# Cross attention of a DiT block: value products in one block, ones by DMA, row maxima moved by transposes, norm values in PSUM

## What was changed

PV_PARTS becomes one part of six tiles, at head 4u + 6 for unit u. The ones are rounded once by ScalarE (76 values on two rows) and repeated into `k_stack` by one DMA. VectorE splits the four maxima of a unit in token layout into `neg_parts`, whose first 96 columns are zero; four transposes put them on rows 96 and 97 of a PSUM bank, and one ScalarE copy places them in `q_stack`. The work tiles of the three normalisations of x are slices of PSUM banks. Semaphores are renamed to match.

```diff
...
 SUMS = (0, 2)
-PV_PARTS = ((0, 1), (2, 3), (4,), (5,))
+PV_PARTS = (tuple(range(CT)),)
...
     splits = {25: ("cproj", 0), 26: ("cproj", 1), 27: (0, 0), 28: (0, 1), 30: (1, 0), 31: (1, 1)}
-    parts = {HPF * (u + 1) + 1 + i: [(u, i)] for u in range(UNITS - 2) for i in range(len(PV_PARTS))}
-    parts.update({HEADS - 3: [(UNITS - 2, 0)], HEADS - 2: [(UNITS - 2, 1), (UNITS - 2, 2)], HEADS - 1: [(UNITS - 2, 3)]})
+    parts = {HPF * (u + 1) + 2: u for u in range(UNITS - 1)}
...
         fill(2 if h < -1 else 4)
-        now = parts.get(h, [])
-        last_parts = [u for u, i in now if i == len(PV_PARTS) - 1]
-        s += [("PVc", u, i) for u, i in now if i > 0] + [("PV", u) for u in last_parts]
+        last_parts = [parts[h]] if h in parts else []
+        s += [x for u in last_parts for x in (("PVc", u, 0), ("PV", u))]
         turn = [("NT", (h + LEAD) // HPF - 1)] if (h + LEAD) % HPF == 0 and 0 < h + LEAD <= HEADS else []
...
             s += turn
-        s += [("PVc", u, i) for u, i in now if i == 0]
         s += [("PVhi", u) for u in last_parts] + back.get(h, []) + later.get(h, [])
...
     u = UNITS - 1
-    s += [("PVlo", u - 1), ("PVc", u, 0), ("PVc", u, 1), ("PVc", u, 2), ("PVc", u, 3), ("PV", u), ("PVhi", u),
+    s += [("PVc", u, 0), ("PV", u), ("PVhi", u),
           ("PVlo", u), ("cproj", 2), ("cproj", 3)]
...
     dve.wait_ge(sem, before)
-    dve.scalar_tensor_tensor(out=work, in0=guess, scalar=-0.5, in1=guess, op0=ALU.mult, op1=ALU.mult).then_inc(sem, 1)
+    dve.tensor_tensor(work, var_eps, guess, ALU.mult).then_inc(sem, 1)
     dve.wait_ge(sem, before + 1)
-    dve.tensor_tensor(work, work, var_eps, ALU.mult).then_inc(sem, 1)
+    dve.scalar_tensor_tensor(out=work, in0=work, scalar=-0.5, in1=guess, op0=ALU.mult, op1=ALU.mult).then_inc(sem, 1)
     dve.wait_ge(sem, before + 2)
...
     bias, ident = sb("bias", [P, BIAS_COLS]), sb("identity", [P, P])
+    ones_r = sb("ones_r", [ROWS - STACK, ONES_RUN], F32R)
     cond, silu = sb("cond", [P, FC, B]), sb("silu", [P, FC, HD])
...
     stats_x, mean_var_x = sb("stats_x", [N, 3, B, 6]), sb("mean_var_x", [N, 3, B, 2])
-    var_eps_x, half_bits_x = sb("var_eps_x", [N, B]), sb("half_bits_x", [N, B], I32)
-    rstd_x, work_x = sb("rstd_x", [N, 3, B]), sb("work_x", [N, B])
+    rstd_x = sb("rstd_x", [N, 3, B])
     stats_c, mean_var_c = sb("stats_c", [P, CT, 6]), sb("mean_var_c", [P, CT, 2])
...
                        ("ca_raw", [P, 2, N], F32), ("ca_lo", [P, FC, T], F32R),
-                       ("neg_top", [N, HEADS], F32), ("nt_hi", [HPF, 2, N], F32R), ("nt_lo", [HPF, 2, N], F32R)]))
-    neg_top, nt_hi, nt_lo = (mem[n] for n in ("neg_top", "nt_hi", "nt_lo"))
+                       ("neg_top", [N, HEADS], F32), ("neg_parts", [N, 2, STACK + 2 * HPF], F32)]))
+    neg_top, neg_parts = mem["neg_top"], mem["neg_parts"]
     recip_c, ca_raw, ca_lo, sums = (mem[n] for n in ("recip_c", "ca_raw", "ca_lo", "sums"))
...
                 sp.wait_ge(sm["sv_mm"], B)
+                sp.wait_ge(sm["ones_rounded"], 1)
+                runs = NH * S // ONES_RUN
+                sp.dma_start(k_stack[STACK:ROWS].bitcast(F32).rearrange("p h s -> p (h s)").rearrange("p (a r) -> p a r", a=runs),
+                             ones_r[:].bitcast(F32).unsqueeze(1).to_broadcast([ROWS - STACK, runs, ONES_RUN])
+                             ).then_inc(ones_landed, 16)
             if bt == 1:
...
                                      dram["q_parts"][part, rows].rearrange("(h d) t -> d h t", d=HD)).then_inc(q_landed[half], 16)
-            elif step[0] == "NT":
-                u = step[1]
-                bt, f = divmod(u, FC)
-                sp.wait_ge(sm["nt_lo_done"], u + 1)
-                for i, part in enumerate((nt_hi, nt_lo)):
-                    sp.dma_start(q_stack[STACK + i:STACK + i + 1, HPF * f:HPF * f + HPF, cols(bt)].bitcast(F32),
-                                 part[:, u % 2, :].bitcast(F32)).then_inc(nt_landed[u % 2], 16)
             elif step[0] == "final":
...
                 u, = arg
-                pe.wait_ge(sm["neg_done"], HPF * (u + 1))
+                pe.wait_ge(sm["neg_lo_done"], u + 1)
                 if u == 0:
+                    pe.wait_ge(sm["neg_cleared"], 1)
                     freed(LAST_OF["gap", NT_BANK])
                 else:
-                    pe.wait_ge(sm["nt_lo_done"], u)
+                    pe.wait_ge(sm["nt_placed"], u)
                     freed(PIECE_BEFORE[step])
-                pe.transpose(bank[0:HPF, NT_BANK, 0:N], neg_top[:, HPF * u:HPF * u + HPF], ident[0:N, 0:N]
-                             ).then_inc(sm["nt_mm"], 1)
+                for j in range(HPF):
+                    mm = pe.transpose(bank[0:ROWS, NT_BANK, j * N:(j + 1) * N], neg_parts[:, u % 2, 2 * j:2 * j + ROWS], ident[0:N, 0:N])
+                mm.then_inc(sm["nt_mm"], 1)
             elif kind == "TS":
...
                 if h % HPF == 0:
-                    pe.wait_ge(nt_landed[h // HPF % 2], 32 * (h // HPF // 2 + 1))
+                    pe.wait_ge(sm["nt_placed"], h // HPF + 1)
                 if h == 0:
                     pe.wait_ge(sm["cleared"], 2)
-                    pe.wait_ge(sm["pool_set"], 3)
+                    pe.wait_ge(ones_landed, 16)
                     freed(LAST_OF["lead", TS_BANK])
...
         act.activation(silu[:, :, 0:B], cond[:], ACT.Silu).then_inc(sm["silu_done"], 1)
+        act.wait_ge(sm["zeroed"], 2)
+        act.activation(ones_r[:], ones[0:ROWS - STACK, 0:1].to_broadcast([ROWS - STACK, ONES_RUN]), ACT.Copy
+                       ).then_inc(sm["ones_rounded"], 1)
         for step in PLAN:
...
                 u, = arg
+                bt, f = divmod(u, FC)
                 act.wait_ge(sm["nt_mm"], u + 1)
-                if u >= 2:
-                    act.wait_ge(nt_landed[u % 2], 32 * (u // 2))
-                act.activation(nt_hi[:, u % 2, :], bank[0:HPF, NT_BANK, 0:N], ACT.Copy).then_inc(sm["nt_hi_done"], 1)
+                act.activation(q_stack[STACK:ROWS, HPF * f:HPF * f + HPF, cols(bt)],
+                               bank[STACK:ROWS, NT_BANK, 0:HPF * N].rearrange("p (j t) -> p j t", j=HPF), ACT.Copy
+                               ).then_inc(sm["nt_placed"], 1)
             elif kind == "TS":
...
+        def scratch(bk, rows, n):
+            at = [bank[0:rows, bk, SCRATCH_AT + i * n:SCRATCH_AT + (i + 1) * n] for i in range(3)]
+            return at[0], at[1].bitcast(I32), at[2]
+
         def token_norm(i, src, dst, before):
...
             dve.wait_ge(sm["mv_x"], B * i + B)
-            rsqrt_seed(dve, sm["rstd_x_done"], RSQRT_STEPS * i, mean_var_x[:, i], var_eps_x[:], half_bits_x[:], rstd_x[:, i])
+            var_eps, half_bits, work = scratch(LN_BANKS[i], N, B)
+            rsqrt_seed(dve, sm["rstd_x_done"], RSQRT_STEPS * i, mean_var_x[:, i], var_eps, half_bits, rstd_x[:, i])
             for r in range(NEWTON_ROUNDS):
-                rsqrt_round(dve, sm["rstd_x_done"], RSQRT_STEPS * i, r, var_eps_x[:], rstd_x[:, i], work_x[:])
+                rsqrt_round(dve, sm["rstd_x_done"], RSQRT_STEPS * i, r, var_eps, rstd_x[:, i], work)
             dve.wait_ge(sm["rstd_x_done"], RSQRT_STEPS * (i + 1))
...
                 dve.wait_ge(sm["m_mm"], h + 1)
+                if h == 0:
+                    dve.memset(neg_parts[:, :, 0:STACK], 0.0).then_inc(sm["neg_cleared"], 1)
                 dve.tensor_reduce(neg_top[:, h:h + 1], bank[0:N, M_BANKS[h % 2]:M_BANKS[h % 2] + 2, 0:HALF], AX.XY, ALU.max, negate=True
                                   ).then_inc(sm["neg_done"], 1)
-            elif kind == "NT":
-                u, = arg
-                dve.wait_ge(sm["nt_hi_done"], u + 1)
-                dve.tensor_tensor(nt_lo[:, u % 2, :], bank[0:HPF, NT_BANK, 0:N], nt_hi[:, u % 2, :].bitcast(F32), ALU.subtract
-                                  ).then_inc(sm["nt_lo_done"], 1)
+                if h % HPF == HPF - 1:
+                    u = h // HPF
+                    four = neg_top[:, HPF * u:HPF * u + HPF]
+                    dve.wait_ge(sm["neg_done"], h + 1)
+                    if u >= 2:
+                        dve.wait_ge(sm["nt_mm"], u - 1)
+                    pair = neg_parts[:, u % 2, STACK:].rearrange("p (j i) -> p j i", i=2)
+                    dve.tensor_copy(pair[:, :, 0].bitcast(F32R), four).then_inc(sm["neg_hi_done"], 1)
+                    dve.wait_ge(sm["neg_hi_done"], u + 1)
+                    dve.tensor_tensor(pair[:, :, 1], four, pair[:, :, 0], ALU.subtract
+                                      ).then_inc(sm["neg_lo_done"], 1)
             elif kind == "PV":
...
                 add_gated_bias(0, 2, "proj")
-            elif kind == "pt" and arg[0] == 0:
-                pool.wait_ge(sm["qk_mm"], 2 * FC)
-                pool.wait_ge(sm["sv_mm"], B)
-                pool.wait_ge(sm["w_lo_pool"], NTH[("split", "k", 1)])
-                pool.memset(k_stack[STACK:ROWS].bitcast(F32), 1.0).then_inc(sm["pool_set"], 2)
-                pool.wait_ge(sm["pool_set"], 3)
```

(17 more changed lines are left out.)

## The computation

```python
# per core: x (2, 100, 512), context (2, 722, 512), 16 heads of 32
shift_a, scale_a, gate_a, shift_m, scale_m, gate_m = split(silu(c) @ W_mod + b_mod, 6)
q, k, v = split(modulate(_ln(x), shift_a, scale_a) @ W_qkv + b_qkv, 3)
x = x + gate_a * (softmax(q @ k.T * scale) @ v @ W_proj + b_proj)       # self attention
q_c = _ln(x) @ W_qc + b_qc
k_c, v_c = split(_ln(context) @ W_kvc + b_kvc, 2)
x = x + softmax(q_c @ k_c.T * scale) @ v_c @ W_cproj + b_cproj          # cross attention
h = gelu(modulate(_ln(x), shift_m, scale_m) @ W_mlp1 + b_mlp1)          # 512 -> 2048 -> 512
x = x + gate_m * (h @ W_mlp2 + b_mlp2)
```

## The kernel as it stood

| | |
|---|---|
| time, median of 3 runs | 315.52 us (311.89 to 320.84) |
| the profiled execution, its own time | 311.65 us |
| its span (slowest core, core 1) | 309.9 us; the cores 303.2 to 309.9 |
| mean granted clock of core 1 | 0.828 |
| busy PE / DVE / ACT / POOL | 269.5 / 157.2 / 111.3 / 90.1 us |
| TS (L738), 192 products | 38.9 us busy, mean 360 ns |
| value products (L757), 384 records | 20.5 us busy, mean 354 ns |
| maxima on DVE (L1141), 32 | 28.9 us busy, mean 909 ns |
| granted clock 155 to 175 us, 185 to 245 us | 1.00, 0.50 |

### Its profile

How to read it: one execution, slowest core, us unless ns; L and a number is a source line. 1 busy time by engine, 2 the same in 40 slices (tenths; PEclk the granted TensorE clock), 3 DMA queues, 4 the chain that set the end, 5 groups by cost and what they waited for, 6 DMA issues and landing times.

```text
span 309.9 us, 5194 instructions; the slowest of 8 cores (303.2 to 309.9 us)
## 1 busy us (share of the span) xinstructions
PE 269.5 (87%) x2018; PEld 232.9 (75%) x2018; DVE 157.2 (51%) x355; ACT 111.3 (36%) x243; POOL 90.1 (29%) x98
## 2 busy tenths in 40 slices
PE   0069999998799999999899999999999952999993
PEld 0057777587799997999787776877889841899993
DVE  2487100568634358333646642544461478587745
ACT  1052325231332341322235332323462252488630
POOL 0041021447000000000008844434574293255600
PEclk9999999999655799999999855555555596699999
DMA  7999977000576656039467995642130349100001
GB/s 168 277 370 343 315 237 265 21 2 0 160 177 143 179 159 142 2 110 262 162 196 177 219 202 167 141 141 77 60 138 2 126 155 354 45 2 0 2 0 54
DMA packets 15822, 44.56 MB, mean 144 GB/s; under 512 B 1966, under 2 KB 5166, under 8 KB 14006
## 3 DMA queue, kind: packets, MB, share of 16 engines
q1 hardware_dynamic: 15798, 44.23, 48.6%
HBM read 37.05 MB, written 7.14 MB: 143 GB/s over the span
## 4 chain that ended last, share of the span: by engine, by line
PE 74%; DMA 12%; DVE 9%; SPq 2%; ACT 2%; issue 1%; DVEq 0%; ACTq 0%
PE bank L738 10%; PE bank L275 8%; DMA mod_raw<-in_w_chunks_dram 6%; PE bank L757 5%; PE bank L713 4%; DMA k_stack<-scratch_k_parts 4%; PE bank L561 4%; PE bank L828 4%; PE bank L282 4%; PE bank L575 3%; PE bank L563 3%; PE bank L562 3%; PE bank L577 3%; PE bank L576 3%; DMA scratch_k_parts<-k_lo 3%; PE bank L657 2%
## 5 line engine op out<-in xcount | busy, mean ns | idle before, releaser
L1269 POOL TENSOR_TENSOR sums<-probs 128x300 f32<-128x300 f32 x32 | 27.5, 859 | 123.1 <-DMA scratch_k_parts<-k_lo 87.5
L1141 DVE TENSOR_REDUCE neg_top<-bank 100x1 f32<-100x724 f32 x32 | 28.9, 909 | 29.4 <-PE bank L713 29.3
L940 ACT ACTIVATE probs<-bank 128x300 f32<-128x300 f32 x64 | 25.9, 420 | 49.0 <-PE bank L738 47.7
L738 PEld LDWEIGHTS bank<-q_stack,k_stack 98*128 98x128 f32 x192 | 36.0, 274 | 6.5 <-issue 4.8
L738 PE MATMUL bank<-q_stack,k_stack 98*128 98x100 f32 x192 | 38.9, 360 | 0.7 <-DMA q_stack<-nt_lo 0.6
L1244 POOL TENSOR_TENSOR mlp_lo<-mlp_raw,mlp_hi 128x512 fp32r<-128x512 f32 x18 | 23.3, 1328 | 17.3 <-ACT mlp_hi L849 17.3
L1067 DVE SCALAR_TENSOR_TENSOR k_lo<-bank,bias,k_hi 128x362 fp32r<-128x362 f32 (+1 forms) x16 | 9.5, 593 | 32.2 <-ACT k_hi L876 32.2
L575 PE MATMUL bank<-c_hi,wk_hi 128*128 128x362 f32 (+1 forms) x64 | 25.0, 390 | 0.0
L548 PE MATMUL bank<-identity,c_raw 128*128 128x128 f32 (+1 forms) x48 | 8.0, 326 | 18.0 <-DVE c_raw L1018 17.5
L713 PE MATMUL bank<-k_stack,q_stack 96*100 96x362 f32 x64 | 22.0, 434 | 1.9 <-DVE neg_top L1141 1.5
L576 PE MATMUL bank<-c_lo,wk_hi 128*128 128x362 f32 (+1 forms) x64 | 23.6, 369 | 0.0
(11 more groups left out here) (144 smaller groups left out, 556.9 us busy)
## 6 DMA issues: line engine op xcount, KB each, us to landing
k_stack<-scratch_k_parts SPq DMA_DIRECT2D x24, 361.0 KB, 5.7
mlp_raw<-in_w_mlp_dram SPq DMA_DIRECT2D x16, 512.0 KB, 5.6
mod_raw<-in_w_chunks_dram SPq DMA_DIRECT2D x6, 1024.0 KB, 18.0
scratch_k_parts<-k_hi SPq DMA_DIRECT2D x8, 361.0 KB, 4.0
scratch_k_parts<-k_lo SPq DMA_DIRECT2D x8, 361.0 KB, 5.2
c_raw<-in_ctx_dram SPq DMA_DIRECT2D x10, 256.0 KB, 5.6
q_stack<-scratch_q_parts SPq DMA_DIRECT2D x6, 200.0 KB, 5.2
wv_raw<-in_w_chunks_dram SPq DMA_DIRECT2D x1, 1024.0 KB, 13.6
```

Source lines behind the costliest of these rows:

```text
L738: mm = pe.matmul(bank[0:n, TS_BANK + t // 3, (t % 3) * N:(t % 3 + 1) * N], k_stack[:, head, at_t:at_t + n], q_stack[:, head, cols(bt)], st ...
L1141: dve.tensor_reduce(neg_top[:, h:h + 1], bank[0:N, M_BANKS[h % 2]:M_BANKS[h % 2] + 2, 0:HALF], AX.XY, ALU.max, negate=True).then_inc(sm["n ...
```

## Timing with the edit

Change in run time: -6.0%.

The changed kernel takes 290.63 us (median of 4 runs, 288.74 to 292.65). The kernel before, run beside it, takes 313.7 us (median of 4). The ratio is 0.9399, with a 95% interval of 0.9229 to 0.9569: about 6% faster, more than twice what was forecast.

The account below looks back on a forecast made before the run. The prediction took the chain of waits as the bound, with cross attention bound by PE at half clock. Memset 3, norm values 4 and cross attention 1 sum to 8 us (2.5%), giving 307.5 us, range 302 to 314.

Parts of the forecast that it names:

- the block of value products: Cross attention, PE at half clock: one block saves about 1.3 us a unit; 6.5 less 1 us, before the transposes.
- The memset: POOL's memset of the ones holds VectorE's add 4.89 us, PE then waits 2.9 us; ones by DMA take off 3 us.
- The norm values: Before the last normalisation result, four VectorE operations of 1.2 us wait for POOL in SBUF; PSUM operands save about 4.1 us.
- The transposes for the maxima: Cross attention: three more transposes a unit at about 0.2 us each, 24 costing 4.8 us against the block's gain.
- The strongest way to the other side: Fewer idle gaps drop the clock to half earlier, over 15 to 20 us, costing some 15 us: 323 us; slower 0.05.

Follow-up runs that it names:

- the two thinned kernels: The changed kernel without the value products of context tiles 1 and 3, once in four blocks (298.61 us), once in one block (293.35 and 297.22 us).

## Looking back

### Why the prediction was wrong

The prediction was 307.5 us with a range of 302 to 314; the kernel took 290.63 us. The direction was right, and the size was missed by a factor of more than two. Two measures are used below beside the time. The mean span is the average of the spans of the eight cores; it fell from 305.8 to 283.4 us, by 22.4 us. The half-clock time is how long a core was granted the lower of TensorE's two levels of clock, 1.2 in place of 2.4 GHz; on average over the cores it fell from 92.1 to 49.0 us.

**The main cause of the measured gain is the clock, above all in cross attention, and it was not in the sum.** The prediction took cross attention as it stood, at a granted clock of 0.50 from 185 to 245 us, and priced the block of value products at that level: 1.3 us a unit for joined products and three switches fewer, less the transposes, 1 us in all. This is the step that failed. In the profiled executions cross attention, counted from the first transposed scores to the last sum products, fell by 11.0 us on the average core, from 85.6 to 74.6 us, and its half-clock time from 64.7 to 38.9 us. With the value products of four heads in one block, the granted clock came back to 1.00 in stretches, 20 times on the eight cores between 160 and 226 us, against once before. With four blocks again in the changed kernel, and nothing else undone, it came back twice, cross attention took 85.0 us, and the mean span was 10.4 us longer; with the block alone in the kernel before it came back 19 times, cross attention took 75.5 us, and the mean span was 9.4 us shorter. The block accounts for 20.0 of the 43.1 us of half-clock time that went.

How much of this is clock, and how much the order itself, can be estimated from cores of one kernel, which run the same program and differ in their clock. In the changed kernel cross attention took 70.1 us on the core with 23.9 us at half clock, and 82.2 us on the one with 61.4 us; with four blocks 71.2 us at 22.7 us, and 91.0 us at 75.7 us. That is 0.32 to 0.37 us for each us at half clock. So of the 10.4 us between four blocks and one, the 19.5 us of half-clock time less are worth 6 to 7 us, and 3 to 4 us are joined products and fewer switches, for which the prediction had 5.5 us. Over the whole kernel the 43.1 us are worth 14 to 16 of the 22.4 us.

Why the block brings the clock back is shown in part. The rises come during it or just behind it: 19 of 20 began 1.6 to 3.8 us after its start, and so did all 19 in the kernel before with the block alone. With a third of the value products left out and still one block, the clock came back 13 times, and cross attention, with less to do, took 76.7 us. So the clock comes back with the long run of products in four column strips; it is not that the rest of the unit is free of them. The Trainium skill, "TensorE: Matmul & The Clock Gate", section "What's actually happening", states that the throttled state is the default and that activity releases it. The trace agrees so far as that the clock of core 2 went from 0.50 to 1.00 between 196 and 199 us, while the block ran; but PE counts as busy for 10.00 of 10 us in half-clock stretches of the kernel before as well, so PE's busy time in the profile does not tell the two apart. What in the run is counted, and why in some units the same block did not raise the clock (core 3 stayed at half clock from about 162 to 223 us), no run here shows.

**The memset: the mechanism was right, the term too small.** The prediction gave 3 us, for PE's idle time behind VectorE, which waits 4.89 us for POOL's memset of the ones. With the memset put back alone PE was idle for 2.9 us there, but the stage up to the first transposed scores grew by 5.0 us and the mean span by 5.4 us. The rest is again the clock: behind the idle time TensorE fell to its lower level for a while (0.67 granted from 80 to 90 us), where the changed kernel is at 1.00.

**The norm values: mechanism and size were right.** The prediction gave 4.1 us, for four small VectorE operations that last 1.2 us each beside POOL's weight splits. With the work tiles back in SBUF alone, the same four operations took 1.18 to 1.29 us again, and 0.16 us as soon as POOL's last split was over, and the stage behind cross attention took 64.5 us in place of 60.3 us, 4.2 us more. The whole kernel grew by less, 2.4 us by mean span, since cross attention, which that edit leaves alone, happened to have less half-clock time (27.8 us for 38.9 us in the profiled executions); why is open. The Trainium skill, "SBUF — State Buffer", section "SBUF: two separate sides", states that VectorE and GpSimd share a pair of ports, which an instruction that uses it holds whole while the other engine's waits. The trace agrees: 1.19 us for an operation on two values, as long as one split of 1.23 us, and 0.17 us for it on a PSUM tile beside the same splits.

**The transposes for the maxima: the price of one was near, the sum of 4.8 us is not seen.** The prediction gave about 0.2 us for each of three more transposes a unit. Four of them take 0.69 us in the chain at half clock and 0.37 us at full clock, so 0.17 and 0.09 us each. But cross attention with four blocks took 85.6 us with the old way of one transpose and two DMAs a unit and 85.0 us with the new one, and with one block 75.5 and 74.6 us. The half-clock time fell by 6.3 and 3.5 us in these pairs; at 0.32 to 0.37 us for each, the transposed maxima cost 0.2 to 1.7 us in all, an estimate. They were not run alone, so what they save elsewhere, and whether they act on the clock, stays open.

The stages add up: in the profiled executions the average core gained 20.8 us, 6.0 before the first transposed scores, 11.0 in cross attention and 3.8 behind it; the memset, the block and the norm values, undone one at a time, gave 5.0, 10.4 and 4.2 us there.

**The strongest way to the other side** was that with fewer idle gaps the clock would fall to half earlier, for 323 us. On four cores it did fall earlier, at 160 to 163 us, where the cores of the kernel before fell at 168 to 181 us; 6 us of that is the earlier start of cross attention. The clock was indeed what decided, but the other way: the block gave more of it back. The range failed since it allowed for a loss of clock, and for no gain of it.

### What to carry to other kernels

Where a stage runs at half clock with PE busy all the time, don't price a change of order at that clock alone. Ask how dense the densest run of products is, and try the order that puts the small, column-tiled products into one run: here that gave some 10 us of 305, of which the saving in switches and joined products was the smaller part (3 to 4 us, by the estimate above). Removing an idle gap of PE can pay almost twice (5.4 us for 2.9 us), as the clock that falls behind it is saved too. Judge each such edit on all the cores, by the half-clock time of each, and stage by stage: an edit worth 4.2 us in its own stage showed as 2.4 us in the whole, because the clock elsewhere moved.

VectorE operations on a few values should not sit in SBUF beside GpSimd work when an engine waits for them: with an operand in PSUM they took 0.17 us in place of 1.2 us.

### What the runs showed of the hardware

- A PE that counts as busy all the time can stay at half clock. In the kernel before core 0 was granted 0.50 from 175 to 215 us with PE busy for 10.00 of every 10 us. In the changed kernel it rose to 1.00 20 times from 160 to 226 us on the eight cores, 19 of them 1.6 to 3.8 us after the start of 48 records of value products in one run, with 16 sum products behind. The 32 records of 32 columns of the modulation values, 1.86 us from 187.15 us on core 2, were not followed by a rise until 197.9 us.
- Less TensorE work need not take less time: without a third of the value products, one block a unit, cross attention took 76.7 us, with 50.9 us at half clock, for 72.3 to 74.6 us, with 27.8 to 38.9 us, in three kernels with the full block.
- Beside 0.50 and 1.00 the trace can show a granted clock of 0.81: cores 0 to 3, one die, had it for 3.7 to 7.5 us at a time, in the profiled executions of the two thinned kernels and in no other.
- A GpSimd memset on 2 partitions (2x11552 elements, 9.73 us) holds a VectorE operation on 6 values a row for 4.86 us, to its end.
- The level of the clock is a matter of each core. In one execution of the changed kernel, core 5 had a mean granted clock of 0.926 and a span of 276.7 us, core 3 had 0.881 and 288.3 us, with the same program on data of the same shape.
